# A decoder layer with a selective scan on one core: another slot table, and a head in another order

## The chip, the cores and the metric

The kernel runs on one core of a Trainium2 chip. The metric is the device time of one execution in microseconds (us). Engine names are those of the profile: PE (TensorE; PEld its weight loads), DVE (VectorE), ACT (ScalarE), POOL (GpSimd), SP (SyncE).

## The reference

The input is x, 16 sequences of 128 tokens with 512 features. The layer has three parts, each followed by a residual sum and a layer norm:

```python
deltaBC = x @ W_dbc.T + b_dbc                     # 128 + 16 + 16 columns
delta = softplus(deltaBC[..., :128] @ W_dt.T + b_dt)
deltaA = exp(delta[..., None] * A)                # 512 channels x 16 states
BX = delta[..., None] * Bmat[:, :, None, :] * x[..., None]
hs = scan of h = deltaA * h + BX over the tokens
y = einsum('blds,bls->bld', hs, Cmat) + D * x
x = layernorm(x + y)
x = layernorm(x + softmax(mask(x @ ctx.T / sqrt(512))) @ ctx)
x = layernorm(x + (sum over 8 factors of x @ factor) / sqrt(8) + bias)
```

## The kernel before

One sequence (its 128 tokens) is a tile t, 0 to 15. A **unit** is one tile, one chunk of 128 channels (c, 0 to 3) and four of the 16 states, laid side by side as 512 columns. Step i of the outer loop works on up to four tiles (lanes) at once, tile i with states 0 to 3, tile i-1 with states 4 to 7, and so on; steps 3 to 15 have 16 units, steps 0, 1, 2 have 4, 8, 12, and steps 16, 17, 18 have 12, 8, 4, together 256 units. The program is written by hand for each engine, and every engine runs its own list in order. Each list is a loop over slots k: slot k holds the engine's part of unit k, and behind it whatever other work is due in that slot. Waits are on semaphores, so an instruction whose input is late holds up all that stands behind it on its engine.

The parts of a unit: ACT makes the decays (L391, exp of delta times A, one instruction for all lanes) and the products (L403, dx times a column of B) well ahead; PE transposes four blocks of products into one of two PSUM buffers bx_ps (L492 from `unit_bx`, called bx below), which waits for the scan two units earlier; DVE scans (L784) from bx_ps into h_sb; POOL multiplies by C (L348), which was stored by DVE and SP in HBM and loaded spread over all partitions (L250); PE transposes the result back and adds it up in y_ps five slots later (`unit_y`, called y).

Two chains of other work are laid over the slots. **Projection** of tile t (`PROJECT`, from slot `project(t)`): PE multiplies x by W_dbc (L502, L505) and adds the bias (L510), ACT copies (L366, L367), PE transposes C (`ct`), DVE copies it (L696), PE forms z with its bias first (L521, L524), ACT computes abs, exp, ln (L373, L377, L381), DVE makes delta (L700), PE transposes it back (`dT`), DVE makes dx (L709). **Finish** of tile t (`FINISH`, from slot `finish(t)`, one slot into the step four after tile t's first): layer norm (DVE L718, L722, L724, POOL L327, DVE L733), transposing x1 (PE, ACT L408), scores (PE L590, L593), maximum (DVE L739, L741), exp (ACT L412), reciprocal and row factor (DVE L747, L749), normalised (ACT L417), transposed (PE, ACT L421), readout (PE L492, L610), a second norm (DVE L718 to L758, ACT L425), transposed (PE, ACT L430), the last product with the bias first (`ffn`, PE L624, L625 in four slots), a third norm (DVE L718, L768) and the store (L268). In the first 47 slots PE also sums the eight factors (`add_factor`), 32 loads of 256 KB by SP.

Before the loop stands a head: loads, the three-part split of the bias rows into bf16 (DVE L679, L682, L684), and the projection of tiles 0 and 1 written out by hand. The slots of a chain are fixed offsets:

```python
PROJECT = dict(lo=0, copy_lo=1, ct=2, copy_ct=2, z=(3, 4), store_ct=3, scale_x=3, sp_abs=5, sp_exp=5, sp_ln=6,
               softplus_end=7, dT=8, delta_x=8, load_xT=-5, load_x=-3)
def finishing(step, k):
    return [t for t in range(NT) if finish(t) + step == k]
```

## Time and profile before

| | |
|---|---|
| runs | 523.51, 523.03, 521.84 us, median 523.03 |
| profiled execution | 521.86 us, its span 520.0 us |
| granted TensorE clock, mean | 0.993 |
| busy | PE 86%, DVE 79%, ACT 78%, PEld 72%, POOL 70% of the span |

The span runs from the first to the last instruction. The busy shares are means over a head, a middle in which a step repeats, and a tail, so windows by stage say more than the page.

### The profile page before, as it was taken

What the parts mean: (1) busy time and instruction counts of PE and PEld (TensorE: products, weight loads), DVE (VectorE), ACT (ScalarE), POOL (GpSimd) and SP (SyncE); (2) the same over time, 40 slices, a digit from 0 to 9 for tenths busy, and PEclk for the clock granted to TensorE, in tenths of its full rate; (3) what the DMA queues carried; (4) which work ended last, traced back from release to release, by engine and by line L of the source; (5) the groups of instructions that cost most, each with busy time, mean ns of one, the idle gap of its engine ahead of it and who ended that gap; (6) DMA issues with size and microseconds to landing.
All of it is one profiled execution on the core that took longest, in us unless ns stands there. A gap on an engine that the chain in (4) does not pass through costs nothing.

```text
span 520.0 us, 8817 instructions
## 1 busy us (share of the span) xinstructions
PE 449.2 (86%) x3264; PEld 371.9 (72%) x3264; DVE 409.1 (79%) x573; ACT 403.1 (78%) x758; POOL 364.8 (70%) x330
## 2 busy tenths in 40 slices
PE   3858798999889989898988989998998999988876
PEld 3848798988677777777677776877777677776532
DVE  4267678798888798888888898888879898998733
ACT  1699999898879787877978787887978796877221
POOL 1166688888768686877769786877869697978311
PEclk9989999999999999999999999999999999999989
DMA  5345649471425151331525132241423121210201
GB/s 189 63 163 183 195 140 248 132 140 49 80 77 104 61 122 61 73 92 43 101 82 103 62 103 81 53 89 64 103 70 94 42 81 42 83 52 29 81 21 40
DMA packets 26268, 47.98 MB, mean 92 GB/s; under 512 B 2865, under 2 KB 3249, under 8 KB 26226
## 3 DMA queue, kind: packets, MB, share of 16 engines
q1 hardware_dynamic: 25282, 46.31, 33.1%
q10 hardware_dynamic: 944, 1.11, 0.6%
q8 instruction: 26, 0.43, 0.3%
q14 instruction: 16, 0.13, 0.1%
HBM read 43.09 MB, written 4.33 MB: 91 GB/s over the span
## 4 chain that ended last, share of the span: by engine, by line
PE 44%; DVE 27%; ACT 19%; issue 8%; DMA 3%; POOLq 0%; POOL 0%; ACTq 0%; DVEq 0%
DVE h_sb L784 18%; PE y_ps L492 9%; PE at_ps L625 8%; PE bx_ps L492 7%; ACT prod_sb L403 7%; ACT a_sb L391 5%; PE pj_ps L593 3%; DVE st_sb L718 3%; PE pj_ps L492 2%; PE at_ps L492 2%; PE pj_ps L502 2%; PE pj_ps L505 2%; PE at_ps L610 2%; PE y_ps L625 2%; DVE o_sb L768 2%
## 5 line engine op out<-in xcount | busy, mean ns | idle before, releaser
L348 POOL TENSOR_TENSOR h_sb<-h_sb,C_sb 128x512 f32<-128x512 f32 x256 | 322.9, 1281 | 69.4 <-DVE h_sb L784 68.9
L784 DVE TENSOR_TENSOR_SCAN h_sb<-a_sb,bx_ps 128x512 f32<-128x512 f32 x256 | 304.3, 1208 | 44.7 <-PE bx_ps L492 39.8
L391 ACT ACTIVATE a_sb<-delta_sb,A_sb 128x508 f32<-128x508 f32 (+3 forms) x304 | 189.2, 641 | 0.0
L403 ACT ACTIVATE prod_sb<-dx_sb,BC_sb 128x512 f32<-128x512 f32 x256 | 180.6, 711 | 2.4 <-PE bx_ps L492 2.0
L492 PE MATMUL bx_ps<-ident_sb,prod_sb 128*128 128x128 f32 x1024 | 157.9, 277 | 14.3 <-DVE h_sb L784 11.0
L492 PEld LDWEIGHTS bx_ps<-ident_sb,prod_sb 128*128 128x128 f32 x1024 | 118.6, 141 | 64.3 <-issue 36.3
L492 PE MATMUL y_ps<-ident_sb,h_sb 128*128 128x128 f32 x1024 | 154.0, 273 | 0.0
L492 PEld LDWEIGHTS y_ps<-ident_sb,h_sb 128*128 128x128 f32 x1024 | 120.7, 141 | 1.1 <-issue 1.1
L327 POOL TENSOR_TENSOR rstd_sb<-ve_sb,mhalf_sb 128x1 f32<-128x1 f32 x48 | 26.3, 549 | 65.6 <-DVE ve_sb L724 65.5
L625 PE MATMUL at_ps<-F_sb,x2T_sb 128*128 128x512 f32 x96 | 49.1, 593 | 0.0
L718 DVE BATCH_NORM_STATS2 st_sb<-at_ps 128x6 f32<-128x512 f32 x24 | 16.8, 699 | 21.8 <-PE at_ps L610 20.8
L322 POOL TENSOR_TENSOR xT_in<-xT_in,D_sb 128x512 f32<-128x512 f32 x16 | 16.6, 1040 | 16.4 <-DVE D_sb L690 10.8
L417 ACT ACTIVATE p_sb<-p_sb,rv_sb 128x128 f32<-128x128 f32 x14 | 5.6, 401 | 26.1 <-DVE rv_sb L749 26.1
L425 ACT ACTIVATE x_sb<-at_ps,nmr_sb,rstd_sb 128x512 f32<-128x512 f32 x12 | 9.3, 778 | 20.3 <-DVE nmr_sb L758 20.3
L718 DVE BATCH_NORM_STATS2 st_sb<-y_ps 128x6 f32<-128x512 f32 x24 | 16.3, 682 | 9.6 <-PE y_ps L625 5.9
L492 PE MATMUL at_ps<-ident_sb,delta_sb 128*128 128x128 f32 x132 | 20.0, 274 | 4.3 <-ACT F_sb L434 2.9
L502 PE MATMUL pj_ps<-xT_in,WdbcT_sb 128*128 128x128 f32 x120 | 16.9, 286 | 4.7 <-DMA WdbcT_sb<-in_WdbcT 4.7
L524 PE MATMUL pj_ps<-lo_sb,WdtT_sb 128*128 128x128 f32 x120 | 19.0, 284 | 0.0
L492 PEld LDWEIGHTS at_ps<-ident_sb,delta_sb 128*128 128x128 f32 x132 | 15.2, 141 | 5.1 <-ACT F_sb L434 3.4
L502 PEld LDWEIGHTS pj_ps<-xT_in,WdbcT_sb 128*128 128x128 f32 x120 | 15.4, 201 | 4.7 <-DMA WdbcT_sb<-in_WdbcT 4.7
L524 PEld LDWEIGHTS pj_ps<-lo_sb,WdtT_sb 128*128 128x128 f32 x120 | 17.9, 201 | 0.5
L412 ACT ACTIVATE p_sb<-pj_ps,nmx_sb 128x128 f32<-128x128 f32 x12 | 4.4, 367 | 16.1 <-DVE nmx_sb L741 16.1
(127 smaller groups left out, 431.6 us busy)
## 6 DMA issues: line engine op xcount, KB each, us to landing
C_sb<-c_spread SPq DMA_DIRECT2D x13, 1024.0 KB, 8.8
delta_sb<-in_factors SPq DMA_DIRECT2D x32, 256.0 KB, 3.7
xT_in<-in_xT SPq DMA_DIRECT2D x16, 256.0 KB, 8.7
x_in<-in_x SPq DMA_DIRECT2D x16, 256.0 KB, 3.0
ctxT_in<-in_ctxT SPq DMA_DIRECT2D x14, 256.0 KB, 2.7
ctx_in<-in_ctx SPq DMA_DIRECT2D x14, 256.0 KB, 2.6
out<-o_sb SPq DMA_DIRECT2D x14, 256.0 KB, 2.0
C_sb<-c_spread SPq DMA_DIRECT2D x2, 768.0 KB, 7.3
```

Of the source, the lines that this page charges most:

```text
L322: nc.gpsimd.tensor_tensor(v, v, D1_sb[:, :].rearrange("p (c a) -> p c a", a=1).to_broadcast((P, C, P)), ALU.mult).then_inc(xd_ready, 1)
L327: nc.gpsimd.tensor_tensor(rstd_sb[:, t, n:n + 1], ve_sb[:, t, n:n + 1], mhalf_sb[:, :], ALU.pow).then_inc(rstd_done[n], 1)
L348: nc.gpsimd.tensor_tensor(h, h, C_sb[:, v.i % 2, v.n, :], ALU.mult).then_inc(hc_ready, 1)
L391: nc.scalar.activation(a_sb[:, g % RA, 0:n, r, 1:], delta_sb[:, c, lanes(i)[0]:lanes(i)[-1] + 1, 1:], ACT.Exp, scale=A_sb[:, c, s:s + 1]). ...
L403: nc.scalar.activation(prod_sb[:, n % RP, r, :], dx_sb[:, j % IT, :], ACT.Copy, scale=BC_sb[:, j, s:s + 1]).then_inc(prod_ready, 1)
L492: return nc.tensor.matmul(dst, src, ident_sb[:, :], start=start, stop=True, is_transpose=True, skip_group_check=True)
L502: last = nc.tensor.matmul(bank(t)[:, 0:R], WdbcT_sb[:, c, 0:R], xT_in[:, t % RX, c, :], start=c == 0, stop=c == C - 1)
L524: last = nc.tensor.matmul(bank(t)[:, c * P:(c + 1) * P], WdtT_sb[:, c * P:(c + 1) * P], lo_sb[:, :], start=False, stop=c == C - 1, skip_gr ...
L593: last = nc.tensor.matmul(place(t).front[:, 0:P], place(t).x1T[:, c, :], place(t).ctxT[:, c, :], start=False, stop=c == C - 1)
L625: last = nc.tensor.matmul(place(t).back, place(t).x2T[:, c, :], F_sb[:, c, :], start=False, stop=c == C - 1)
L718: nc.vector.bn_stats(st_sb[:, t, n, :], src).then_inc(st_done[n], 1)
L784: nc.vector.tensor_tensor_scan(h_sb[:, k % RH, :], flat(a_sb[:, v.group % RA, v.n, :, :]), bx_ps[:, k % 2, :], 0.0, ALU.mult, ALU.add).the ...
```

## The change

- `project(t)` goes; projections of tiles 2, 3 and 4 have tables of their own (`EARLY`), the others go by `PROJECT` from the first slot of their step. `FINISH` has other offsets, and tiles 13, 14 and 15 have exceptions (`LATE`). Factor n comes three slots earlier.
- The four products of a tile's first lane are made by DVE for tiles 0 to 3 (`first_products`), straight from the PSUM bank and x, with tile 0's first chunk apart. ACT leaves those 16 out.
- The bias rows are in two tensors. The one with the B, C and delta biases (160 columns in place of 672) is split in the head, the one of the last product (512 columns) at slot 6.
- In z the bias comes last. In the head, lo no longer waits for the bias, z(0) comes before ct(0), z(1) before ct(1), tiles 0 and 1 use other PSUM banks, and PE starts with 30 small matmuls whose result is not used. The order of a few loads changes.
- The row factor is a `tensor_scalar` with rs as pointer scalar, where it was a `scalar_tensor_tensor` with rs as second tensor.

```diff
+WARM = 30
...
+PROJECT = dict(lo=12, copy_lo=13, ct=13, copy_ct=13, z0=16, z1=17, store_ct=17, scale_x=15, sp_abs=18, sp_exp=18,
+               sp_ln=19, softplus_end=20, dT=21, delta_x=21, load_xT=8, load_x=8)
+EARLY = {
+    2: dict(lo=1, copy_lo=2, ct=3, copy_ct=2, z0=4, z1=5, store_ct=4, scale_x=2, sp_abs=4, sp_exp=6, sp_ln=6,
+            softplus_end=7, dT=8, delta_x=8, load_xT=-1, load_x=0),
+    3: dict(lo=10, copy_lo=12, ct=11, copy_ct=12, z0=14, z1=14, store_ct=13, scale_x=13, sp_abs=15, sp_exp=15,
+            sp_ln=16, softplus_end=16, dT=18, delta_x=18, load_xT=5, load_x=4),
+    4: dict(lo=20, copy_lo=21, ct=23, copy_ct=23, z0=26, z1=27, store_ct=26, scale_x=23, sp_abs=27, sp_exp=28,
+            sp_ln=30, softplus_end=29, dT=31, delta_x=30, load_xT=16, load_x=17),
+}
+FINISH = dict(z1_stats=0, z1_mean=2, rstd0=1, x1_norm=3, x1T=5, x1T_copy=5, scores=6, max=6, probs=8, rv=8, pn=9,
+              pT=10, pT_copy=10, readout=11, z2_stats=11, z2_mean=12, rstd1=12, z2_shift=14, x2_norm=16, x2T=16,
+              x2T_copy=17, ffn0=18, ffn1=19, ffn2=20, ffn3=21, z3_stats=21, z3_mean=22, rstd2=23, z3_norm=25,
+              store_out=25, load_ctxT=9, load_ctx=13)
+LATE = {
+    13: dict(z2_mean=12, rstd1=12, z2_shift=14, x2_norm=15, x2T=17, x2T_copy=17, ffn0=18, max=7, rstd0=0,
+            x1_norm=3, x1T=5, x1T_copy=5, scores=6, probs=7, ffn1=20, ffn2=21, ffn3=22, z3_stats=22, z3_mean=23,
+            store_out=27),
+    14: dict(z3_mean=23, probs=9, x1T=6, store_out=23, rstd1=14, pT_copy=12),
+    15: dict(ffn1=21, ffn2=21, pn=9, readout=13, rstd2=24, rstd0=0, x2T_copy=19, probs=9, rv=9, pT=11, pT_copy=11,
+            z2_stats=12, z2_mean=13, rstd1=13, z2_shift=15, x2_norm=17),
+}
+FACTORS = (3, 42)
...
-def project(t):
-    return {0: -20, 1: -10, 2: 0, 3: 10, 4: 20}.get(t, FIRST[t - 2] + 13 if t >= 2 else 0)
-PROJECT = dict(lo=0, copy_lo=1, ct=2, copy_ct=2, z=(3, 4), store_ct=3, scale_x=3, sp_abs=5, sp_exp=5, sp_ln=6,
-               softplus_end=7, dT=8, delta_x=8, load_xT=-5, load_x=-3)
-FINISH = dict(z1_stats=0, z1_mean=1, rstd0=1, x1_norm=3, x1T=5, x1T_copy=6, scores=7, max=7, probs=9, rv=9, pn=10,
-              pT=11, pT_copy=11, readout=12, z2_stats=12, z2_mean=13, rstd1=13, z2_shift=15, x2_norm=16, x2T=17,
-              x2T_copy=18, ffn=(19, 20, 21, 22), z3_stats=22, z3_mean=23, rstd2=23, z3_norm=25, store_out=25,
-              load_ctxT=8, load_ctx=13)
...
+def project_slot(step, t):
+    return EARLY[t][step] if t in EARLY else FIRST[t - 2] + PROJECT[step]
+def finish_slot(step, t):
+    return finish(t) + LATE.get(t, FINISH).get(step, FINISH[step])
...
 def factor_slot(n):
-    return 6 + n * 42 // FP
+    return FACTORS[0] + n * FACTORS[1] // FP
+def first_by_dve(i, j):
+    return i == j and j < IT
...
+        raw_sb, rest_sb, sel_raw = prod_sb[0:KB, 3, 0, 0:NB], prod_sb[0:KB, 3, 1, 0:NB], prod_sb[0:KB, 4, 0, :]
+        ffn_raw, ffn_rest = C_sb[0:KB, 1, 2, :], C_sb[0:KB, 1, 3, :]
+        part_sb = sb("part_sb", KB, D, dt=BF16)
...
-            return at_ps if t == 1 else pj_ps
+            return y_ps[:, 3, :] if t == 1 else pj_ps[:, :]
...
+        def bc_bank(t):
+            return y_ps[:, 1 + t, :] if t < 2 else pj_ps[:, :]
...
             load_xT(0)
+            sp.dma_start(A_sb[:, :, :], A_log).then_inc(alog_in, 16)
             load_xT(1)
-            sp.dma_start(A_sb[:, :, :], A_log).then_inc(alog_in, 16)
             load_x(0)
-            sp.dma_start(mask_sb[:, :], mask).then_inc(mask_in, 16)
             load_x(1)
             load_xT(2)
+            sp.dma_start(mask_sb[:, :], mask).then_inc(mask_in, 16)
+            sp.dma_start(ffn_raw, ffn_bias_rows).then_inc(ffn_bias_in, 16)
...
             def copy_lo(t):
-                act.wait_ge(lo_ready, t + 1)
...
+                act.wait_ge(lo_ready if t < 2 else bc_ready, t + 1)
+                nc.scalar.activation(lo_sb[:, :], bank(t)[:, 0:R], ACT.Identity, bias=blo_sb[:, :]).then_inc(lo_copied, 1)
+            def copy_bc(t):
+                act.wait_ge(bc_ready, t + 1)
+                nc.scalar.activation(BC_sb[:, t, :], bc_bank(t)[:, R:R + 2 * S], ACT.Copy).then_inc(bc_copied, 1)
...
+                if first_by_dve(i, j):
+                    return
...
+            act.wait_ge(alog_in, 16)
+            nc.scalar.activation(A_sb[:, :, :], A_sb[:, :, :], ACT.Exp).then_inc(A_exp, 1)
             act.wait_ge(blo_in, 16)
             copy_lo(0)
-            act.wait_ge(alog_in, 16)
-            nc.scalar.activation(A_sb[:, :, :], A_sb[:, :, :], ACT.Exp).then_inc(A_exp, 1)
+            copy_bc(0)
             sp_abs(0)
             sp_exp(0)
             sp_ln(0)
             copy_lo(1)
+            copy_bc(1)
             act.wait_ge(A_ready, 1)
             act.wait_ge(zeroed, 1)
             for r in range(Q):
                 decays(0, r)
...
+                last.then_inc(lo_ready, 1)
+            def proj_bc(t):
+                for c in range(C):
+                    nc.tensor.matmul(bc_bank(t)[:, R:R + 2 * S], xT_in[:, t % RX, c, :], WdbcT_sb[:, c, R:R + 2 * S],
                                      start=c == 0, stop=False)
                 if t == 0:
-                    pe.wait_ge(ones_ready, 1)
                     pe.wait_ge(biases_ready, PARTS)
+                nc.tensor.matmul(bc_bank(t)[:, R:R + 2 * S], ones_sb[:, :], biases_sb[:, 0:2 * S], start=False, stop=True
+                                 ).then_inc(bc_ready, 1)
...
             def proj_z(t, chunks):
                 if 0 in chunks:
-                    pe.wait_ge(ct_copied, t + 1)
-                    nc.tensor.matmul(bank(t)[:, :], biases_sb[:, D + 2 * S:NB], sel_sb[:, :], start=True, stop=False,
-                                     skip_group_check=True)
+                    pe.wait_ge(lo_copied, t + 1)
+                    if t >= 2:
+                        pe.wait_ge(ct_copied, t + 1)
                 for c in chunks:
-                    last = nc.tensor.matmul(bank(t)[:, c * P:(c + 1) * P], WdtT_sb[:, c * P:(c + 1) * P], lo_sb[:, :],
-                                            start=False, stop=c == C - 1, skip_group_check=True)
+                    nc.tensor.matmul(bank(t)[:, c * P:(c + 1) * P], WdtT_sb[:, c * P:(c + 1) * P], lo_sb[:, :],
+                                     start=c == 0, stop=False, skip_group_check=True)
                 if C - 1 in chunks:
-                    last.then_inc(z_ready, 1)
+                    if t == 0:
+                        pe.wait_ge(sel_ready, 1)
+                    nc.tensor.matmul(bank(t), biases_sb[:, 2 * S:NB], sel_sb[:, :], start=False, stop=True,
+                                     skip_group_check=True).then_inc(z_ready, 1)
...
-                if v.c == 0:
-                    pe.wait_ge(prod_ready, Q * (n + 1))
+                if v.c == 0 and first_by_dve(v.i, v.j):
+                    pe.wait_ge(first_ready, v.j + 1)
+                elif v.c == 0:
+                    pe.wait_ge(prod_ready, products_by_act(n))
+                elif first_by_dve(v.i, v.j) and v.j == 0:
+                    pe.wait_ge(first_rest_ready, 1)
...
+            pe.wait_ge(ones_ready, 1)
+            for n in range(WARM):
+                nc.tensor.matmul(bx_ps[:, 0, 0:P], ones_sb[:, :], ones_sb[:, :], start=True, stop=True)
             pe.wait_ge(Wdbc_in, 16)
             proj_lo(0)
+            proj_bc(0)
+            pe.wait_ge(Wdt_in, 16)
+            proj_z(0, range(C))
             pe.wait_ge(ident_in, 16)
             proj_ct(0)
-            pe.wait_ge(Wdt_in, 16)
-            pe.wait_ge(sel_ready, 1)
-            proj_z(0, range(C))
             proj_lo(1)
+            proj_bc(1)
             proj_dT(0)
+            proj_z(1, range(C))
             proj_ct(1)
-            proj_z(1, range(C))
...
+            def split(raw, rest, dst, n, done):
+                for part in range(PARTS):
+                    v = raw if part == 0 else rest
+                    nc.vector.tensor_copy(part_sb[:, 0:n], v).then_inc(bias_step, 1)
+                    dve.wait_ge(bias_step, 5 * done + 2 * part + 1)
+                    rows = slice(32 * part, 32 * part + 32)
+                    nc.vector.tensor_copy(dst[rows, :], part_sb[rows, 0:n]).then_inc(biases_ready, 1)
+                    if part < PARTS - 1:
+                        nc.vector.tensor_tensor(rest, v, part_sb[:, 0:n], ALU.subtract).then_inc(bias_step, 1)
+                        dve.wait_ge(bias_step, 5 * done + 2 * part + 2)
+                        dve.wait_ge(biases_ready, PARTS * done + part + 1)
...
+            split(raw_sb, rest_sb, biases_sb, NB, 0)
...
+            def first_products(t):
...
+                for d, done in (((0, P), first_ready), ((P, D), first_rest_ready)) if t == 0 else (((0, D), first_ready),):
+                    d = slice(*d)
+                    for r in range(Q):
+                        s = Q * (t % IT) + r
+                        last = nc.vector.scalar_tensor_tensor(prod_sb[:, n % RP, r, d], bank(t)[:, d], BC_sb[:, t, s:s + 1],
+                                                              x_in[:, t % 2, d], ALU.mult, ALU.mult)
+                    last.then_inc(done, 1)
...
+                nc.vector.tensor_scalar(rv_sb[:, n], mx_sb[:, n], -BIG / 2, rs_sb[:, n], ALU.is_ge, ALU.mult
+                                        ).then_inc(rv_done, 1)
...
             copy_ct(0)
             softplus_end(0)
+            first_products(0)
+            delta_x(0)
             copy_ct(1)
-            delta_x(0)
...
+                    first_products(1)
                     delta_x(1)
...
+                if k == 6:
+                    dve.wait_ge(ffn_bias_in, 16)
+                    split(ffn_raw, ffn_rest, ffn_bias_sb, D, 1)
...
+                    if first_by_dve(t, t):
+                        first_products(t)
```

Loops call `finishing("pT", k)` and the like. The first place is DVE in the middle of a step, slots 8 to 13 of a full step, from the maximum of the scores (mx_sb) on; h_sb rows are scans, rv_sb is the row factor, o_sb the third norm, st_sb<-at_ps the readout's statistics. Before:

```order
L739 TENSOR_REDUCE mx_sb<-pj_ps 128x1
L741 TENSOR_SCALAR nmx_sb<-mx_sb 128x1
L784 SCALAR_TENSOR_TENSOR h_sb<-a_sb,bx_ps 128x512 x2
L768 TENSOR_SCALAR o_sb<-at_ps,mv_sb,rstd_sb 128x512
L747 RECIPROCAL rs_sb<-sum_sb 128x1
L749 SCALAR_TENSOR_TENSOR rv_sb<-mx_sb,rs_sb 128x1
L784 SCALAR_TENSOR_TENSOR h_sb<-a_sb,bx_ps 128x512 x3
L718 BN_STATS st_sb<-at_ps 128x6
```

With the change:

```order
L820 TENSOR_REDUCE mx_sb<-pj_ps 128x1
L822 TENSOR_SCALAR nmx_sb<-mx_sb 128x1
L864 SCALAR_TENSOR_TENSOR h_sb<-a_sb,bx_ps 128x512 x2
L828 RECIPROCAL rs_sb<-sum_sb 128x1
L830 TENSOR_SCALAR rv_sb<-mx_sb,rs_sb 128x1
L864 SCALAR_TENSOR_TENSOR h_sb<-a_sb,bx_ps 128x512
L849 TENSOR_SCALAR o_sb<-at_ps,mv_sb,rstd_sb 128x512
L864 SCALAR_TENSOR_TENSOR h_sb<-a_sb,bx_ps 128x512 x2
L799 BN_STATS st_sb<-at_ps 128x6
```

The reciprocal and the row factor stand one scan earlier and ahead of o_sb, and the statistics one scan earlier. The second place is ACT, around the second norm x_sb; a_sb rows are decays, prod_sb products, sp_sb the softplus, x2T_sb the copy that the last product waits for. Before:

```order
L425 ACTIVATE x_sb<-at_ps,nmr_sb,rstd_sb 128x512
L391 ACTIVATE a_sb<-delta_sb,A_sb 128x4x127
L403 ACTIVATE prod_sb<-dx_sb,BC_sb 128x512
L373 ACTIVATE sp_sb<-pj_ps 128x512
L377 ACTIVATE sp_sb<-sp_sb 128x512
L391 ACTIVATE a_sb<-delta_sb,A_sb 128x4x127
L403 ACTIVATE prod_sb<-dx_sb,BC_sb 128x512
L381 ACTIVATE sp_sb<-sp_sb 128x512
L430 ACTIVATE x2T_sb<-at_ps 128x512
```

With the change:

```order
L470 ACTIVATE x_sb<-at_ps,nmr_sb,rstd_sb 128x512
L434 ACTIVATE a_sb<-delta_sb,A_sb 128x4x127
L448 ACTIVATE prod_sb<-dx_sb,BC_sb 128x512
L416 ACTIVATE sp_sb<-pj_ps 128x512
L420 ACTIVATE sp_sb<-sp_sb 128x512
L475 ACTIVATE x2T_sb<-at_ps 128x512
L434 ACTIVATE a_sb<-delta_sb,A_sb 128x4x127
L448 ACTIVATE prod_sb<-dx_sb,BC_sb 128x512
L424 ACTIVATE sp_sb<-sp_sb 128x512
```

The copy x2T_sb stands one slot earlier: a decay, a product and the ln no longer come before it. The third place is DVE from the selector cast in the head to the second scan. Before:

```order
L688 CAST sel_sb<-prod_sb 96x512
L690 TENSOR_SCALAR D_sb<-D_sb 128x4
L691 MEMSET a_sb 128x48
L696 COPY ct_sb<-pj_ps 16x128
L773 TENSOR_SCALAR A_sb<-A_sb 128x64
L700 SCALAR_TENSOR_TENSOR delta_sb<-pj_ps,sp_sb 128x4x128
L696 COPY ct_sb<-at_ps 16x128
L709 TENSOR_TENSOR dx_sb<-pj_ps,x_in 128x512
L784 SCALAR_TENSOR_TENSOR h_sb<-a_sb,bx_ps 128x512
L700 SCALAR_TENSOR_TENSOR delta_sb<-at_ps,sp_sb 128x4x128
L784 SCALAR_TENSOR_TENSOR h_sb<-a_sb,bx_ps 128x512
```

With the change:

```order
L753 CAST sel_sb<-prod_sb 96x512
L755 TENSOR_SCALAR A_sb<-A_sb 128x64
L757 TENSOR_SCALAR D_sb<-D_sb 128x4
L762 COPY ct_sb<-y_ps 16x128
L766 SCALAR_TENSOR_TENSOR delta_sb<-pj_ps,sp_sb 128x4x128
L789 SCALAR_TENSOR_TENSOR prod_sb<-pj_ps,BC_sb,x_in 128x128 x4
L789 SCALAR_TENSOR_TENSOR prod_sb<-pj_ps,BC_sb,x_in 128x384 x4
L775 TENSOR_TENSOR dx_sb<-pj_ps,x_in 128x512
L762 COPY ct_sb<-y_ps 16x128
L864 SCALAR_TENSOR_TENSOR h_sb<-a_sb,bx_ps 128x512
L766 SCALAR_TENSOR_TENSOR delta_sb<-y_ps,sp_sb 128x4x128
L864 SCALAR_TENSOR_TENSOR h_sb<-a_sb,bx_ps 128x512
```

The memset is gone from here, eight pieces of tile 0's products stand ahead of dx_sb and the first scan, and the copy of C for tile 1 comes after dx_sb.

## Rows read from the trace of the kernel before

**Rows 1.** The page, busy time of each engine, share of the span, instructions.

```profile
PE 449.2 (86%) x3264; PEld 371.9 (72%) x3264; DVE 409.1 (79%) x573; ACT 403.1 (78%) x758; POOL 364.8 (70%) x330
```

**Rows 2.** Windows: stretch, its length, busy time per engine, TensorE clock, DMA share, GB/s.

```profile
0.00:23.79 23.79, 13.87 (x65) 12.52 (x66) 6.92 (x16) 8.69 (x19) 2.52 (x8) 1.00 0.39 125
23.79:73.65 49.86, 39.19 (x332) 37.30 (x331) 34.44 (x34) 49.61 (x102) 33.08 (x27) 0.97 0.57 171
73.65:124.95 51.30, 48.33 (x417) 44.98 (x414) 42.88 (x50) 47.32 (x84) 43.27 (x39) 1.00 0.60 150
124.95:391.63 266.68, 239.46 (x1764) 196.78 (x1764) 225.83 (x316) 219.03 (x396) 203.21 (x181) 1.00 0.32 81
391.63:476.33 84.70, 75.64 (x544) 61.09 (x545) 78.20 (x108) 67.09 (x130) 70.96 (x64) 1.00 0.22 63
476.33:520.00 43.67, 32.76 (x150) 19.28 (x148) 20.85 (x53) 11.37 (x30) 11.80 (x15) 0.96 0.12 42
```

**Rows 3.** Waits, 225 to 254.62 us (one step): who waited, us, times, longest.

```profile
ACT p_sb L417 <- DVE rv_sb L749: 2.1, 1, 2.1
...
DVE st_sb L718 <- PE at_ps L610: 2.0, 1, 2.0
...
ACT x_sb L425 <- DVE nmr_sb L758: 1.8, 1, 1.8
```

**Rows 4.** Timeline, same step: start, duration, operation, [idle before <-releaser].

```profile
234.15 0.68 DVE L749 SCALAR_TENSOR_TENSOR rv_sb<-mx_sb,rs_sb 128x1 f32<-128x1 f32 x1
...
234.75 3.43 DVE L784 TENSOR_TENSOR_SCAN h_sb<-a_sb,bx_ps 128x512 f32<-128x512 f32 x3
...
236.94 1.06 PE L502 MATMUL pj_ps<-xT_in,WdbcT_sb 128*128 128x128 f32 x8
...
239.15 1.02 PE L610 MATMUL at_ps<-ctx_in,pT_sb 128*128 128x512 f32 x2
...
249.66 0.57 ACT L430 ACTIVATE x2T_sb<-at_ps 128x512 f32<-128x512 f32 x1
...
250.28 0.39 PE L624 MATMUL at_ps<-biases_sb,ones_sb 96*128 96x512 bf16 x1 [1.25 <-ACT x2T_sb L430]
...
252.68 1.02 PE L625 MATMUL at_ps<-F_sb,x2T_sb 128*128 128x512 f32 x2
...
253.54 0.60 PE L492 MATMUL bx_ps<-ident_sb,prod_sb 128*128 128x128 f32 x4
...
253.98 0.60 PE L492 MATMUL y_ps<-ident_sb,h_sb 128*128 128x128 f32 x4
...
254.18 1.22 DVE L784 TENSOR_TENSOR_SCAN h_sb<-a_sb,bx_ps 128x512 f32<-128x512 f32 x1 [0.37 <-PE bx_ps L492]
```

**Rows 5.** Timeline: a small DVE operation beside a GpSimd one.

```profile
230.69 1.28 POOL L348 TENSOR_TENSOR h_sb<-h_sb,C_sb 128x512 f32<-128x512 f32 x1
...
230.90 0.15 DVE L741 TENSOR_SCALAR nmx_sb<-mx_sb 128x1 f32<-128x1 f32 x1
...
232.31 2.50 POOL L348 TENSOR_TENSOR h_sb<-h_sb,C_sb 128x512 f32<-128x512 f32 x2 [0.34 <-DVE h_sb L784]
```

**Rows 6.** Timeline of the head, and one row of the DMA issues up to 30 us.

```profile
6.56 0.51 DVE L679 CAST part_sb<-prod_sb 96x672 bf16<-96x672 f32 x1 [6.56 <-DMA prod_sb<-in_bias_rows]
...
10.55 0.33 DVE L682 COPY biases_sb<-part_sb 32x672 bf16<-32x672 bf16 x1
...
15.07 0.60 ACT L373 ACTIVATE sp_sb<-pj_ps 128x512 f32<-128x512 f32 x1 [3.16 <-PE pj_ps L524]
...
23.79 1.22 DVE L784 TENSOR_TENSOR_SCAN h_sb<-a_sb,bx_ps 128x512 f32<-128x512 f32 x1 [3.41 <-PE bx_ps L492]
...
prod_sb<-in_sel_rows ACTq DMA_DIRECT2D x1, 192.0 KB, 7.7
```

**Rows 7.** Timeline of the tail, two operations on the last token tile.

```profile
495.73 1.16 PE L593 MATMUL y_ps<-delta_sb 128*128 128x128 f32 x8
...
501.10 0.15 DVE L747 RECIPROCAL rs_sb<-sum_sb 128x1 f32<-128x1 f32 x1
```

175 lines of the change are left out of this document (80 added, 95 removed).

## The prediction

> **What bounds the kernel now.** I read the page first [rows 1]: PE is busy 86% of the span, DVE and ACT near 79%. No engine is full, so waits between engines set the time, not one engine's work. The windows by stage come next [rows 2], cut at the starts of scans. They show four stages. The head runs to the first scan at 23.79 us. In steps 0 to 2, ACT is busy 49.61 of 49.86 us, so it is the bound there. Steps 3 and 4 take 51.30 us with PE busy 48.33. Steps 5 to 13 take 266.68 us, nine equal steps of 29.63, with PE at 90%. Behind them the load falls. The waits of one such step [rows 3] and its timeline [rows 4] tell where the rest of 29.63 us goes.
>
> PE's own list for a full step, at the spacing of its instructions: a block of four transposes takes 0.44 us (253.54 to 253.98), one 512-column product 0.86 (252.68 to 253.54), projection and readout together 3.07 (236.94 to 239.15, and 0.86 more) [rows 4]. With 32 blocks for bx and y, about five more blocks, scores at 1.24 and four last products, it is about 25.2 us. DVE's list, 16 scans at 1.12 us (three in a row take 3.43, the last of them 1.2) and some fifteen operations of 0.1 to 0.7, is about 24.2. ACT is busy 219.03/9 = 24.3. So 4.4 us of a step are waits that PE cannot hide.
>
> In the step shown they are these. The row factor is late: reciprocal and factor stand behind a scan and o_sb, and the factor itself takes 0.68 us; ACT waits 2.1 for it, and PE behind ACT for the transposed probabilities. DVE waits 2.0 for the readout. ACT waits 1.8 for the second norm's shift, and PE 1.25 before the last product, since ACT does decay, product, softplus and ln between x_sb and x2T_sb [rows 3, 4].
>
> **The change, part by part.** *Slots in the full steps.* I walk one step with the new lists and the rows' own durations. Time 0 is bx of slot 3. The last product's first piece follows y at 0.88; then PE runs without a gap to bx of slot 8 at about 10.3, with one short wait: the transpose of x1 at 6.87 waits for dx (DVE has scan, delta, x1 and scan in front, so dx is done at 6.83). Scores are in at 9.05 and the maximum at 10.4. DVE scans slot 8 at 10.95 and slot 9 at 12.27, and by then the probabilities are exponentiated, so the row factor is out at 13.8. ACT, which reaches that place at 13.3, waits 0.5 instead of 2.1. The transposed probabilities follow at 14.4 in PE's list without a wait. The bx of slot 12 waits for the scan of slot 10 until 14.9, projection and readout run from 15.8 to 18.9, and the readout's statistics start at 19.1; DVE has come there at 17.8 and waits 1.3 instead of 2.0. From there DVE is the chain: the scan of slot 13 at 19.7, then 14, 15, and the shift is out at 23.5, as ACT arrives. PE takes x2T after z at 25.4, ACT copies it at 26.8, which lets the last product start at 27.4. PE comes to that product at 26.7 + 0.88 = 27.6, without a wait. Bx of the next slot 3 is at 26.7, so a step takes 26.7 in place of 29.63. Nine steps: -26.3 us.
>
> What moves with it: rstd0 is asked of POOL one slot ahead of DVE's mean, so POOL's multiply of slot 2 waits until about 3.0. Y of slot 2 is due at 8.6, which covers it; without that cover PE would wait up to 1.2. SP's loads of the next x and context keep four slots or more before use, and the load of C waits for POOL as before. I cost both at nothing.
>
> *Row factor.* Its 0.68 us end at 234.83, and the POOL multiplies beside it at 234.81 [rows 4, 5]; it waited for POOL. I take 0.16 for the new form, because the maximum's scaling is also a tensor_scalar of one column from SBUF to SBUF, lies wholly inside a POOL multiply and takes 0.15 [rows 5]. The bounds are 0.16 and 1.3 (a whole multiply). The Trainium skill, "SBUF — State Buffer", section "Who interferes with whom", says that a VectorE operation in a two-port mode blocks against GpSimd, and "Advanced Engine Details and Errata", "Mode Summary", has SBUF to SBUF operations in such a mode. By that the new form could stall like the old one, which the rows of one column do not show. That case is rival A.
>
> *Last steps.* Steps 14 to 17's start (391.63 to 476.33, 84.70 us) have the same finish chain with less and less projection, and DVE busy 78.20. I take 2.7 and 2.0 for steps 14 and 15 and 1.8 for the next two: -6.5 (bounds -2 and -9).
>
> *Tail.* 43.67 us, PE busy 32.76. The last tile's scores start at 495.73, its reciprocal only at 501.10 [rows 7], behind the statistics of tile 13. The new order keeps these ahead, but the row factor of tile 13 comes before the last scan. I take -3 (bounds +1 and -6).
>
> *Head.* Now z(0) is ready at 15.07 because the bias split runs from 6.56 to 10.88, 4.3 us, and lo, C and z follow in a row [rows 6]. With lo free of the bias, the selector rows become the last input. They landed at 2.62 + 7.7 = 10.3; they now come behind the identity but with 190 KB less in front, so 10.7, then cast 0.42 and the product 0.6: z at 11.8, 3.3 earlier. To delta and its transpose it is as before; then DVE has tile 0's products, 0.7 and 1.9, dx 0.67 and a copy 0.28 before the first scan, which I put at 18.8: -5 (bounds -2 and -8). The 30 matmuls run from 1 us on, while PE has nothing; if they last beyond 4.7 they delay lo, which has 4 us to spare before z.
>
> *Steps 0 to 2.* Twelve products leave ACT here, at 0.61 spacing: -7.3, so ACT's list is 42.3. DVE takes them at 0.6 and the split of 512 columns, 4.3 x 512/672 = 3.3 [rows 6]: 34.44 + 7.2 + 3.3 = 44.9. So DVE becomes the bound, and with some waits I take 46.9: -3 (bounds +2 and -6). The split now runs beside POOL's multiplies. The Trainium skill, "SBUF — State Buffer", section "Who interferes with whom", says two-input SBUF operations on VectorE block against GpSimd, which the 0.68 us of the row factor agrees with; by it the five large pieces would cost up to one multiply each, 6 us, half of it covered.
>
> *Steps 3 and 4.* PE is the bound, with the factors; finish 0 gains as above in its first half only: -1.7 (bounds 0 and -4; the factor loads have less time to land).
>
> The sum: -5 -3 -1.7 -26.3 -6.5 -3 = -45.5. The profiled execution took 521.86, so 476.4; it is 1.2 under the median of the runs, 523.03. Against that median I forecast 477.5 us.
>
> **The rivals.** *A: the row factor still stalls.* It would meet the multiply of slot 9 and cost about 1.1 us of the chain from slot 9 to 12 in each of some 12 steps: +13, 490. For it: the same operands in SBUF. Against it: [rows 5].
>
> *B: the waits move rather than go.* My step leaves only 1.5 us over PE's list, where the kernel before had 4.4. In-order lists that meet within 0.2 us at three places (x1's transpose, pT, the last product) may miss each other in turn. With half of the saving lost, 28.2 a step, nine steps and their followers give +16: 493.
>
> *C: slower.* ACT is held by instructions that are now placed earlier. Its list is 24.3, so its waits before came to 5.3 a step. The copies of x1 and x2 stand one slot earlier, each directly behind PE work of the same slot. If ACT arrives first at both and the other waits stay, decays come late to the next chunk's scan, and the step is 24.3 + 5.3 + 2.6 = 32.2. It decides from 5.3 us of ACT waits a step on. Twelve steps at +2.6 against -13 elsewhere: 523 + 31 - 13 = 541. Against it: in the walk ACT waits under 2.5.
>
> *D: head and start give nothing* (DVE takes what ACT loses, or the factor loads bound it): +8, 485. This lies within the forecast's own range.
>
> **How the numbers follow.** My forecast with D in it has 0.72 and gives 466 to 488 by the bounds above; A has 0.08, B 0.14, C 0.05, no change at all 0.01. For 8 in 10 I take 466 to 496, which holds the first three but for their edges. A measurement here can tell 0.3%, 1.6 us, from no change. Faster: 0.94; same: 0.01; slower: 0.05. The likeliest case gives 477.5.
>
> **What would show it.** In the profile of the changed kernel: scans of the same slot in successive steps 26.7 us apart (29.63 refutes the walk); PE's wait before the last product gone and DVE's for the readout near 1.3; the row factor at 0.16 while POOL is busy; first scan near 18.8; ACT with gaps in steps 0 to 2 and DVE the fullest there. If the row factor's row shows 0.6 or more, it is A. If ACT is idle over 5 us a step with scans waiting for decays, it is C.

## The result, and the profile after

The changed kernel takes 501.94 us (median of 504.12, 504.28, 499.75, 499.56) where the kernel before took 522.52 beside it: ratio 0.9604, 95% interval 0.954 to 0.9669. It is faster, but 24 us short of the forecast, and outside its range. The profiled execution took 504.12 us, 27.7 more than the 476.4 of my sum. The page, with the granted clock (PEclk) and PE's busy tenths in 40 slices:

```profile
PE 458.0 (91%) x3294; PEld 385.8 (77%) x3294; DVE 415.1 (83%) x601; ACT 394.5 (79%) x742; POOL 364.9 (73%) x330
...
PE   8875979798999999999999999999999999989785
...
PEclk9977979899999999999999999999999999999789
```

The kernel before had 86% for PE [rows 1]; now 91%. Part of that is no work but slowness: the clock row has dips at the start and at the end. The windows of the changed kernel, cut at scans as in [rows 2], steps 0 to 2 and 3 to 4 apart:

```profile
0.00:20.52 20.52, 18.00 (x95) 16.31 (x96) 7.55 (x25) 7.44 (x16) 2.52 (x8) 1.00 0.45 134
20.52:79.03 58.51, 45.80 (x336) 43.99 (x335) 45.40 (x55) 42.23 (x90) 32.48 (x27) 0.82 0.54 161
79.03:134.03 55.00, 49.46 (x412) 46.27 (x411) 43.70 (x52) 47.15 (x84) 43.55 (x39) 0.97 0.52 127
134.03:377.20 243.17, 234.71 (x1766) 197.10 (x1765) 221.19 (x316) 219.45 (x396) 203.31 (x181) 1.00 0.34 89
377.20:457.02 79.82, 75.41 (x547) 61.27 (x546) 76.28 (x108) 67.57 (x131) 69.76 (x63) 1.00 0.24 67
457.02:502.30 45.28, 34.61 (x148) 20.90 (x146) 21.00 (x52) 10.68 (x29) 13.27 (x16) 0.89 0.11 41
```

| stage, us | before | forecast | after | miss |
|---|---|---|---|---|
| head | 23.79 | 18.8 | 20.52 | +1.7 |
| steps 0 to 2 | 49.86 | 46.9 | 58.51 | +11.6 |
| steps 3, 4 | 51.30 | 49.6 | 55.00 | +5.4 |
| steps 5 to 13 | 266.68 | 240.4 | 243.17 | +2.8 |
| steps 14 to 17 | 84.70 | 78.2 | 79.82 | +1.6 |
| tail | 43.67 | 40.7 | 45.28 | +4.6 |

The middle came as walked, 27.02 us a step for 26.7. Steps 0 to 4 got 12.4 us slower than before instead of 4.7 faster, and the tail longer. In steps 0 to 2 no engine is full (PE 45.80, DVE 45.40 and ACT 42.23 of 58.51 us; ACT was 49.61 of 49.86 [rows 2]), so nothing there is bound by one engine's list. PE's waits from 20 to 134 us:

```profile
PE pj_ps L538 <- DVE delta_sb L766: 7.2, 3, 5.2
PE at_ps L538 <- DMA delta_sb<-in_factors: 3.4, 2, 1.9
PE pj_ps L548 <- DMA xT_in<-in_xT: 3.2, 1, 3.2
```

The longest, 5.2 us, seen in the timeline (one PE wait with what stands ahead of it on DVE):

```profile
37.02 1.22 DVE L864 TENSOR_TENSOR_SCAN h_sb<-a_sb,bx_ps 128x512 f32<-128x512 f32 x1 [2.46 <-ACT a_sb L434]
...
38.16 0.40 DVE L740 CAST part_sb<-C_sb 96x512 bf16<-96x512 f32 x1
...
38.32 1.37 POOL L388 TENSOR_TENSOR h_sb<-h_sb,C_sb 128x512 f32<-128x512 f32 x1 [2.40 <-DVE h_sb L864]
38.59 1.25 DVE L743 COPY ffn_bias_sb<-part_sb 32x512 bf16<-32x512 bf16 x1
...
42.42 0.28 DVE L743 COPY ffn_bias_sb<-part_sb 32x512 bf16<-32x512 bf16 x1
...
43.87 0.67 DVE L766 SCALAR_TENSOR_TENSOR delta_sb<-pj_ps,sp_sb 128x512 f32<-128x512 f32 x1
...
44.59 1.11 PE L538 MATMUL pj_ps<-ident_sb,delta_sb 128*128 128x128 f32 x4 [5.21 <-DVE delta_sb L766]
...
45.50 1.06 PE L538 MATMUL at_ps<-ident_sb,delta_sb 128*128 128x128 f32 x4
...
46.35 1.06 PE L538 MATMUL bx_ps<-ident_sb,prod_sb 128*128 128x128 f32 x4
```

The split of the last product's bias holds DVE from 38.16 to 42.70 us; then a scan, then delta of tile 2, for which ln was ready at 40.80. PE stands still until then, and after the wait a block of four takes 0.85 us (45.50 to 46.35) where it takes 0.44 in [rows 4]: the granted clock of 40 to 45 us reads 0.65 and of 45 to 50 us 0.67, a mix of full speed and of its lower level, 1.2 of 2.4 GHz. The Trainium skill, "TensorE: Matmul & The Clock Gate", section "HAM oscillation — how this bites in real kernels", has a kernel whose TensorE waits for a load in each round and runs what follows at half clock, so that it pays for the wait and once more behind it. The trace agrees, with the 0.85 for 0.44 us, here behind a wait for DVE. The same follows the waits of 1.3 and 1.5 us at 27 and 29 us (0.54 at 30 to 35) and of 3.2 at 68 us (0.50 at 70 to 75).

A full step of the changed kernel (answers to [rows 4]):

```profile
245.37 0.58 ACT L475 ACTIVATE x2T_sb<-at_ps 128x512 f32<-128x512 f32 x1
...
246.19 0.38 PE L678 MATMUL at_ps<-ffn_bias_sb,ones_sb 96*128 96x512 bf16 x1
...
259.01 0.21 DVE L830 TENSOR_SCALAR rv_sb<-mx_sb,rs_sb 128x1 f32<-128x1 f32 x1
...
259.25 0.40 ACT L462 ACTIVATE p_sb<-p_sb,rv_sb 128x128 f32<-128x128 f32 x1 [0.46 <-DVE rv_sb L830]
...
264.61 0.70 DVE L799 BATCH_NORM_STATS2 st_sb<-at_ps 128x6 f32<-128x512 f32 x1 [1.32 <-PE at_ps L663]
```

The row factor takes 0.21 beside a GpSimd multiply (257.75 to 260.27), ACT waits 0.46 for it, DVE 1.32 for the readout (walk: 0.5 and 1.3), and PE's last product (246.19) starts without a wait.

### The profile page after: what moved, and what is told of

It reads as the page before. It is cut to its first block, busy times and chain, and to the rows that moved or that the text cites. A ratio compares the mean times of both kernels' runs of the same rounds, so it can differ in the third digit from the quotient of the medians.

```text
span 502.3 us, 8909 instructions
## 1 busy us (share of the span) xinstructions
PE 458.0 (91%) x3294; PEld 385.8 (77%) x3294; DVE 415.1 (83%) x601; ACT 394.5 (79%) x742; POOL 364.9 (73%) x330
## 4 chain that ended last, share of the span: by engine, by line
PE 59%; DVE 25%; DMA 8%; issue 4%; ACT 2%; POOL 1%; ACTq 0%; SPq 0%; POOLq 0%; DVEq 0%
DVE h_sb L864 17%; PE y_ps L538 13%; PE bx_ps L538 13%; PE at_ps L679 8%; PE at_ps L538 4%; DMA delta_sb<-in_factors 3%; PE pj_ps L538 3%; PE pj_ps L646 3%; PE pj_ps L548 3%; PE pj_ps L571 2%; PE pj_ps L554 2%; DMA xT_in<-in_xT 2%; DVE st_sb L799 2%; PE at_ps L663 2%; DMA prod_sb<-in_sel_rows 2%
## 5 line engine op out<-in xcount | busy, mean ns | idle before, releaser
L538 PE MATMUL bx_ps<-ident_sb,prod_sb 128*128 128x128 f32 x1024 | 159.6, 279 | 12.9 <-DVE h_sb L864 11.5
L448 ACT ACTIVATE prod_sb<-dx_sb,BC_sb 128x512 f32<-128x512 f32 x240 | 170.4, 713 | 0.7 <-PE bx_ps L538 0.7
L538 PEld LDWEIGHTS bx_ps<-ident_sb,prod_sb 128*128 128x128 f32 x1024 | 121.5, 143 | 61.7 <-issue 35.2
L367 POOL TENSOR_TENSOR rstd_sb<-ve_sb,mhalf_sb 128x1 f32<-128x1 f32 x48 | 26.3, 548 | 58.9 <-DVE ve_sb L805 57.9
L799 DVE BATCH_NORM_STATS2 st_sb<-at_ps 128x6 f32<-128x512 f32 x24 | 16.7, 696 | 20.1 <-PE at_ps L663 14.1
L538 PE MATMUL at_ps<-ident_sb,delta_sb 128*128 128x128 f32 x128 | 22.2, 301 | 3.4 <-DMA delta_sb<-in_factors 3.4
L453 ACT ACTIVATE x1T_sb<-pj_ps 128x512 f32<-128x512 f32 x12 | 7.2, 597 | 20.1 <-PE pj_ps L538 20.1
L548 PE MATMUL pj_ps<-xT_in,WdbcT_sb 128*128 128x128 f32 x120 | 18.0, 298 | 3.5 <-DMA xT_in<-in_xT 3.2
L538 PEld LDWEIGHTS at_ps<-ident_sb,delta_sb 128*128 128x128 f32 x128 | 17.2, 158 | 4.3 <-DMA delta_sb<-in_factors 3.8
L416 ACT ACTIVATE sp_sb<-pj_ps 128x512 f32<-128x512 f32 x15 | 9.0, 597 | 11.0 <-PE pj_ps L576 11.0
L538 PE MATMUL pj_ps<-ident_sb,delta_sb 128*128 128x128 f32 x60 | 10.3, 298 | 7.2 <-DVE delta_sb L766 7.2
```

The costliest lines, as they stand in the source:

```text
L367: nc.gpsimd.tensor_tensor(rstd_sb[:, t, n:n + 1], ve_sb[:, t, n:n + 1], mhalf_sb[:, :], ALU.pow).then_inc(rstd_done[n], 1)
L448: nc.scalar.activation(prod_sb[:, n % RP, r, :], dx_sb[:, j % IT, :], ACT.Copy, scale=BC_sb[:, j, s:s + 1]).then_inc(prod_ready, 1)
L538: return nc.tensor.matmul(dst, src, ident_sb[:, :], start=start, stop=True, is_transpose=True, skip_group_check=True)
L548: last = nc.tensor.matmul(bank(t)[:, 0:R], WdbcT_sb[:, c, 0:R], xT_in[:, t % RX, c, :], start=c == 0, stop=c == C - 1)
L799: nc.vector.bn_stats(st_sb[:, t, n, :], src).then_inc(st_done[n], 1)
```

## The experiments

Stages are read from the profiled execution of each, at the same scans as above. In every descendant of the changed kernel but a1, steps 5 to 13 took 243.1 to 243.2 us and steps 14 to 17 from 79.5 to 79.9. One start is not the same from one execution to the next even with the same code: the tail's fill (t1) changes nothing ahead of 450 us, and its step 5 starts at 131.69, not 134.03. So below 2.5 us a single profile does not tell. In g2 and the three below that change only its head or its tail's table, step 5 starts at 121.21 (g2), 121.24 (h0), 121.09 (h1) and 122.12 (l0).

| kernel | first scan | steps 0-2 | steps 3, 4 | step 5 starts | tail | median | ratio |
|---|---|---|---|---|---|---|---|
| changed | 20.52 | 58.51 | 55.00 | 134.03 | 45.28 | 501.94 | 0.960 |
| e1 late split | 21.26 | 53.00 | 56.15 | 130.41 | 43.7 | 498.51 | 0.955 |
| e2 fill | 20.86 | 53.56 | 54.99 | 129.41 | 42.8 | 497.36 | 0.955 |
| e3 early loads | 21.45 | 53.71 | 54.60 | 129.76 | 41.35 | 499.22 | 0.957 |
| e4 factors at 6 | 21.23 | 50.81 | 52.53 | 124.57 | 44.1 | 494.48 | 0.949 |
| c1 these four, tail fill | 21.17 | 48.11 | 56.55 | 125.83 | 44.5 | 495.45 | 0.950 |
| g1 GpSimd split, factors at 6 | 21.59 | 48.32 | 52.79 | 122.70 | 44.1 | 490.76 | 0.939 |
| g2 g1 with early loads | 21.12 | 47.39 | 52.70 | 121.21 | 42.93 | 488.89 | 0.936 |
| r1 g2, factors at 3 | 21.05 | 49.06 | 55.00 | 125.11 | 45.3 | 496.23 | 0.951 |
| r2 g2, DVE split at 6 | 21.54 | 51.85 | 52.78 | 126.17 | 46.7 | 493.78 | 0.945 |
| f1 changed, ACT products | 21.46 | 57.54 | 55.03 | 134.03 | 41.37 | 502.22 | 0.961 |
| p1 g2, ACT products | 20.93 | 53.88 | 52.72 | 127.53 | 41.4 | 494.44 | 0.948 |

**The four suspects of the start, one at a time.** e1 moves the split, in pieces, into slots 32 to 36, e2 fills PE's waits with unused matmuls, e3 loads tile 4 earlier, e4 puts the factors back. Each diff shows its main lines.

```diff
 e1
+SPLIT_AT = 32
...
-        ffn_raw, ffn_rest = C_sb[0:KB, 1, 2, :], C_sb[0:KB, 1, 3, :]
+        ffn_raw, ffn_rest = x1_sb[0:KB, :], o_sb[0:KB, :]
...
-                if k == 6:
-                    dve.wait_ge(ffn_bias_in, 16)
-                    split(ffn_raw, ffn_rest, ffn_bias_sb, D, 1)
+                if SPLIT_AT <= k <= SPLIT_AT + 4:
+                    ffn_piece(k - SPLIT_AT)
...
 e2
+            def fill(bank, n):
+                for _ in range(n):
+                    nc.tensor.matmul(bank[:, 0:P], ones_sb[:, :], ones_sb[:, :], start=True, stop=True)
...
+                if k == 20:
+                    fill(y_ps[:, 3, :], 40)
...
+                if k == 2:
+                    fill(at_ps, 30)
...
+                if k == 8:
+                    fill(y_ps[:, 3, :], 45)
 e3
-            sp_ln=30, softplus_end=29, dT=31, delta_x=30, load_xT=16, load_x=17),
+            sp_ln=30, softplus_end=29, dT=31, delta_x=30, load_xT=10, load_x=10),
 e4
-FACTORS = (3, 42)
+FACTORS = (6, 42)
```

> The changed kernel with the split of the last product's bias (eight DVE operations, 4.5 us in one block at slot 6) moved to slots 32 to 36, one or two operations a slot, its rows kept in x1_sb and o_sb. Theory S (the block at slot 6 delays delta of tile 2 from about 40 to 43.87 us, PE waits 5.2 us for it and falls to half its clock): the scan of unit 7 comes 4 to 5 us earlier, step 1 takes 18 to 19 us in place of 23.06, PE's wait before the transposes of delta shrinks to under 1.5 us and its clock stays high there, and the whole comes to 495 to 498. Rival R (the start is bound by PE's clock and the factor loads, the split fills idle DVE time): less than 1.5 us gained, 500 to 502.

Step 1 took 17.52 us for 23.06, and PE's wait for delta fell from 5.2 to 2.2 us, so S names the cost of that step rightly; but step 3, into which the split moved, became 29.81 for 28.50, and of the gain 3.6 us were left by step 5. The total, 498.51, lies between the two ranges.

> The changed kernel with bf16 matmuls of 128 columns whose result is not used: 30 in slot 2 ahead of the transpose of C of tile 2, 45 in slot 8 ahead of the transposes of delta of tile 2, 40 in slot 20 ahead of the projection of tile 4, the three places where PE waits and then runs at a granted clock of about 0.5. They take 0.06 to 0.11 us each, so 2 to 5 us a place, in time in which PE waited 1.3 to 1.5, 5.2 and 3.2 us. Theory K (the half clock behind each wait is what lengthens the start): the granted clock reads 1.00 at 31 to 35, 45 to 48 and 70 to 75 us, and the time falls by 4 to 7 us, to 495 to 498. Rival S (the waits themselves are the cost and PE has time to spare behind them): the clock rises but the time moves by less than 1.5 us, 500 to 503, or it grows where the fill overruns the wait.

With the 30 and the 40 the clock reads 1.00 from 20 to 40 and from 50 to 85 us. The 45 last 2.7 us, less than the wait; PE still waits 2.7 us and the clock reads 0.63 and 0.69 from 40 to 50. Step 2 falls from 25.12 to 21.87. So the clock has a share of its own: step 5 starts 4.6 us earlier, of which up to 2.3 can be chance.

> The changed kernel with the loads of xT and x of tile 4 issued at slot 10 instead of 16 and 17 (on SP's queue ahead of five factor loads). Theory L (PE's wait of 3.2 us for xT at 68 us and the half clock for 5 to 9 us behind it come from a load queued behind factor loads): the wait is gone, step 2's and 3's start move 3 to 5 us earlier, total 497 to 499. Rival: the factor loads behind it come later in their turn and PE waits for those instead, so the total moves by under 1.5 us, 500 to 502.5.

The wait for xT is gone and step 2 is 22.27, nearly as short as with the fill. The rest is within what one start differs from another.

> The changed kernel with the first factor added at slot 6 as in the kernel before, not at slot 3; all 32 spread as before. Theory F (the earlier factors make PE wait 1.5 us for the first load at slot 3 and add PE work to the stretch that then runs at half clock): steps 0 and 1 get 1.5 to 3 us shorter, total 498 to 500. Rival (PE has the same factors to add anyway before slot 47, and they now crowd step 3): step 1 gets shorter by under 1 us and step 3 or 4 longer by as much, total 501 to 503.

I expected 1.5 to 3 us; step 5 starts 9.5 us earlier. Steps 1, 2 and 3 take 3.1, 3.8 and 3.2 less; the wait for xT is gone without any change of the loads. Both theories fall as to size. By the medians, e4 alone of the four is clear of the changed kernel: the interval of its ratio is 0.9471 to 0.9505, where those of e1, e2 and e3 (0.952 to 0.9585, 0.9513 to 0.9587, 0.9527 to 0.9605) overlap the changed kernel's. What these three do is read from their profiles.

**Together, and the split where an engine is idle.**

> The changed kernel with the four start edits and the tail's fill together: factors from slot 6, the split at slots 32 to 36, loads of tile 4 at slot 10, unused matmuls at slots 2, 8 (30) and 20 (10) and in the tail. Theory (clock and late delta are separate costs, partly the same microseconds): scan of step 5 at 120 to 122 us in place of 134.03, tail 42, total 487 to 490. Rival (the factors' work of PE bounds steps 1 to 4 whatever stands around it): scan of step 5 at 124 as with the factors alone, total 491 to 494.

No better than the factors alone, as the rival had it, if not for its reason. Step 3 shows the likely cause: it takes 29.30 us, where e4 has 25.31, with DVE busy 26.17 us for 20.43 and PE waiting 3.1 us for scans. So g1 gives the split to GpSimd in the head:

```diff
             scale_x(0)
+            ffn_split([0])
             scale_x(1)
+            ffn_split([1, 2])
```

> The changed kernel with the first factor at slot 6 and the split of the last product's bias made by GpSimd between the head's multiplies and its first unit, where it idles about 5 us, so that neither DVE at slot 6 nor DVE in step 3 has it. Theory (the split and the factors are two separate costs): step 1 near 16 as in the run with everything, step 3 near 25.3 as with the factors alone, scan of step 5 at 120 to 122, total 489 to 491. Rival (GpSimd needs much more than 8 us for the eight operations and becomes what unit 0 waits for, or what is gained in step 1 is lost before step 5): scan of step 5 at 124 or later, total 493 to 496.

> As the run before it, with the loads of xT and x of tile 4 at slot 10 in place of 16 and 17. Theory: with the factors at slot 6 PE no longer waits for xT of tile 4, so this changes nothing, within 1 us of the run before it. Rival: with step 1 four us shorter the load is late again, and the early load gives 2 to 4 us.

GpSimd needs 6.0 us for the eight operations and is done by 21.2 us, before unit 0's multiply at 22.49. Step 1 takes 17.43 us in g1 and 16.10 in g2, step 3 25.57 and 25.48: the theory of g1 held, its scan of step 5 0.7 us above the range. The windows of g2, first scan to step 3 and to step 5:

```profile
21.12:68.51 47.39, 38.75 (x324) 36.59 (x325) 41.34 (x48) 42.65 (x91) 32.18 (x27) 0.96 0.67 184
68.51:121.21 52.70, 48.96 (x422) 45.70 (x421) 43.71 (x51) 46.52 (x83) 43.59 (x40) 1.00 0.59 146
```

47.39 us is near what my sum had for steps 0 to 2 (46.9), now at a clock of 0.96. That agreement is in part luck: the sum had the split in DVE's list, which here has none, and no engine is full (ACT 42.65, DVE 41.34 of 47.39 us). g2 beats both kernels by a clear margin: 488.89 us, ratio 0.9356 (0.9331 to 0.9382). The early loads give 1.5 us at the start of step 5, less than chance can; l0, with the same start, has 17.34 us for step 1, as g1 has.

**Each put back alone.**

> The version with split on GpSimd and early loads, but the first factor at slot 3 again. Theory (the factors from slot 3 make PE wait for their loads and take its slack in steps 1 to 3, so that it waits in other places and its clock falls): scan of step 5 at 125 to 129 in place of 121.21, total 493 to 497. Rival (they only hurt together with the late delta): scan of step 5 within 1.5 us of 121.2, total 488 to 491.

> The version with factors from slot 6 and early loads, but the split on DVE at slot 6 again. Theory (the block of 4.5 us delays delta of tile 2 by 3 to 4 us whatever the factors do): step 1 takes 19.5 to 20 us in place of 16.1, scan of step 5 at 124.5 to 125, total 492 to 494. Rival (it hurts only with the early factors): scan of step 5 within 1.5 us of 121.2, total 488 to 491.

Both theories held, r2's stage times being about 1 us above its ranges, and both ratios (0.9481 to 0.9535, 0.9419 to 0.948) are clear of g2's. Factors from slot 3 cost 3.9 us by step 5, the split at slot 6 costs 5.0 (step 1: 20.68 for 16.10). Together, and with the late loads, they cost 134.03 - 121.21 = 12.8. The parts, with 1.5 for the loads, come to 10.4; the 2.4 left are no more than one start differs from another (t1's would leave 0.1), so it is not shown that they cost more together. What the runs do show of the pair is the load of xT: PE waits 3.2 us for it with late loads and factors from slot 3, not with early loads (e3) nor with factors from slot 6 (e4, g1). The same edit in the kernel before:

```diff
 before.py
-    return 6 + n * 42 // FP
+    return 3 + n * 42 // FP
```

> The kernel before with one edit: the first factor at slot 3 in place of 6. Theory F2 (factors at slot 3 wait for their load and push PE into its low clock, whatever stands around them): steps 0 to 3 get 2 to 6 us longer, total 524 to 528. Rival F3 (the harm comes only with a PE that the new head and early projections leave without slack; here ACT bounds steps 0 to 2): under 1 us, 521 to 523.

522.28 us beside 522.15, ratio 0.9998 (0.9974 to 1.0023): F3 by the total. Its stages qualify that. Step 1, in which ACT is full, stays (16.00 for 15.81 us) where g2 loses 2.0. But step 3 gets 3.0 us longer here too (27.93 for 24.97, with a wait of 2.8 us for a factor's load for 1.5), as from g2 to r1 (28.50 for 25.48). Step 2 makes up for part of it (22.28 for 23.94, a step that took 25.23 in b1 with the same start), and step 5 starts at 125.50 for 124.95. That a late PE costs nothing beside a full ACT is thus seen in step 1; why step 2 gets shorter is not shown.

**The first products.** f1 gives them back to ACT in the changed kernel, p1 in g2.

```diff
 def first_by_dve(i, j):
-    return i == j and j < IT
+    return False
...
```

> The changed kernel with the sixteen first products of tiles 0 to 3 made by ACT again (in the head for tile 0), the split of the bias left at slot 6. Theory P (the products are worth little here, since ACT idles 20 us between the first scan and that of step 3): the first scan comes about 0.5 us earlier or later, step 2 changes by under 1 us, the total is within 2 us of the changed kernel, 500 to 504. Rival Q, my forecast's sum (ACT bounds the start, twelve products are 7.3 us of it): plus 3 to 7, 505 to 509.

> The version with factors from slot 6, split on GpSimd and early loads, and the sixteen first products made by ACT again. Theory P2 (with the late delta gone ACT becomes the bound of steps 0 to 2, as my forecast had it): steps 0 to 2 take 50 to 53 us in place of 47.4, total 492 to 496. Rival P0 (ACT has slack here even so): within 1 us of the version with DVE's products, 488 to 490.

In the changed kernel the products on DVE are worth nothing; step 5 starts at 134.03 in both. In g2 they are worth 6.3 us by step 5 and 5.6 in the median (494.44 for 488.89). My term was 7.3 us off ACT's list: near in size, and hidden in the changed kernel, where PE waits 5.2 us for the delta behind the split whoever makes the products. Not all of the 6.3 need be ACT's list: p1's first 50 us have ACT at 44.91 and PE's clock at 0.80, and PE waits there up to 2.0 us for ACT's copies and products.

```profile
21.00:71.00 50.00, 41.65 (x292) 39.60 (x291) 30.65 (x30) 44.91 (x94) 29.90 (x24) 0.80 0.58 164
```

**The row factor.** a1 puts the old form into the changed kernel, b1 the new form into the kernel before.

```diff
 a1 (b1 the other way round)
-                nc.vector.tensor_scalar(rv_sb[:, n], mx_sb[:, n], -BIG / 2, rs_sb[:, n], ALU.is_ge, ALU.mult
+                nc.vector.scalar_tensor_tensor(rv_sb[:, n], mx_sb[:, n], -BIG / 2, rs_sb[:, n], ALU.is_ge, ALU.mult
```

> The changed kernel with the row factor as the scalar_tensor_tensor of the kernel before, nothing else. Theory (the two-tensor form waits for GpSimd and takes 0.6 to 0.7 us or more where the new one takes 0.21, and lies on the chain from the maximum to the readout): a step takes 27.5 to 28.1 us in place of 27.02, total plus 6 to 13 us. Rival (the slots have taken it off the chain, ACT waited 0.5 us for it): less than 0.2 us a step, plus 0 to 2.

> The kernel before with one edit: the row factor as a tensor_scalar with the pointer scalar. Theory (the two-tensor form waits for GpSimd, which here costs 0.68 in place of 0.21 us and lies on the chain that ACT and PE wait for): a full step takes 29.1 to 29.3 us in place of 29.63, total minus 4 to 7. Rival (ACT's list between the second norm and x2T_sb takes up what comes earlier): a step moves by under 0.15 us, total minus 0 to 2.

a1: 512.71 us, a step takes 28.08 for 27.02. b1: 516.94, ratio 0.9885 (0.9854 to 0.9917), a step takes 29.16 for 29.63. Both theories held. The sixteen instructions of L830 in a1 (minimum, median, maximum in ns), and one in its timeline:

```profile
L830 DVE SCALAR_TENSOR_TENSOR rv_sb<-mx_sb,rs_sb x16: 160/1277/1285, 122.3 to 493.4; 128x1 f32<-128x1 f32 x16
...
261.46 2.52 POOL L388 TENSOR_TENSOR h_sb<-h_sb,C_sb 128x512 f32<-128x512 f32 x2 [0.24 <-DVE h_sb L864]
...
262.71 1.28 DVE L830 SCALAR_TENSOR_TENSOR rv_sb<-mx_sb,rs_sb 128x1 f32<-128x1 f32 x1
```

It starts as GpSimd's second multiply starts, and ends with it, 1.28 us for one column; in the kernel before it came in the middle of one and took 0.68 [rows 4]. In b1 and in the changed kernel the new form takes 0.212 to 0.216 each time. The Trainium skill, "SBUF — State Buffer", section "Who interferes with whom", says that an instruction with two SBUF inputs waits for a GpSimd instruction that reads; the trace agrees, with 1.28 us. The rest of a step's 2.6 us comes from the slots: 29.63 to 28.08 with the old form in both, 1.55 us; the form then gives 1.06 on the new slots but 0.47 on the old.

**The tail, its table, and the head.** t1 puts 8 to 12 unused matmuls ahead of each PE step of tiles 14 and 15 and ahead of tile 13's last product; l0 empties `LATE` in g2; h0 sets `WARM = 0` in g2; h1 sets it to 33 and adds 4 and 10 such matmuls before z of tile 0 and its bias product.

> The changed kernel with unused bf16 matmuls of 128 columns only behind the last scans: 8 to 12 ahead of each step of tiles 13, 14 and 15 at which PE waits (transpose of x1, scores, transposed probabilities, last product). Theory K (the tail is long because PE, idle for a third of 465 to 472, runs at half clock from 472 to 482): the clock reads 1.00 through the tail, and it goes from 45.28 to about 42 us; the total falls by 3, to about 499. The run of the early loads had the same tail at full clock by chance, in 41.35. Rival (the tail's chains of DVE, ACT and POOL set it): no more than 1 us gained, and a loss where the fill stands ahead of ready work.

> The same version with the table of exceptions for tiles 13, 14 and 15 empty. Theory L1 (the gain of steps 14 to 17 comes with the full steps' table, the exceptions serve the tail alone): steps 14 to 17 within 0.5 us of 79.8, the tail 2 to 4 us longer than 42.95, total 491 to 493. Rival L2 (the exceptions do nothing): total within 1 us, 488 to 490.

> The same version without the 30 unused matmuls at the start. Theory W0 (they gain nothing: with them the eight matmuls of the first projection take 2.07 us, as in the kernel before that had none): the first scan and the total within 0.5 us, 488 to 490. Rival: PE's speed in the head comes later without them, first scan 1 to 2 us later, 490 to 491.

> The same version with 33 unused matmuls at the start, 4 ahead of z of tile 0 and 10 ahead of its bias product, so that PE has no gap from 1 to 12 us. Theory W1 (PE's slow matmuls in the head are due to its gaps): the eight matmuls of a projection fall from 2.07 to near 1.06 us somewhere before 12 us and the first scan comes 1 to 3 us earlier. Rival W2 (the gaps are not the reason, or the head is bound by loads and the softplus chain): eight matmuls still take about 1.9 to 2.1 us up to 17 us and the first scan moves by under 0.5 us.

The tail of t1 is 44.5 us, its median 500.36: the fill keeps the clock up at first but it reads 0.80 and 0.85 later, and theory K gets 0.8 us where it wanted 3. What the clock is worth there is seen better without fill. Tails with the same instructions, of the changed kernel and of h0, cut at the same distances from the last step's scan:

```profile
457.02:471.97 14.95, 12.89 (x84) 9.60 (x83) 10.59 (x22) 4.90 (x15) 9.99 (x10) 0.99 0.17 57
471.97:481.97 10.00, 8.84 (x28) 5.73 (x27) 2.19 (x9) 2.57 (x8) 0.55 (x1) 0.51 0.06 22
481.97:502.30 20.33, 12.88 (x40) 5.57 (x38) 8.22 (x22) 3.20 (x6) 2.74 (x5) 1.00 0.10 39
```

```profile
444.25:459.20 14.95, 12.88 (x87) 9.59 (x84) 10.69 (x22) 4.91 (x15) 10.01 (x10) 1.00 0.16 54
459.20:469.20 10.00, 7.63 (x32) 3.84 (x30) 4.30 (x17) 2.56 (x8) 1.19 (x3) 1.00 0.08 26
469.20:485.60 16.40, 10.25 (x33) 4.72 (x33) 6.01 (x15) 3.21 (x6) 2.10 (x4) 0.93 0.12 48
```

To 14.95 us they are alike, PE busy 12.89 and 12.88. Then the one has a clock of 0.51 for 10 us and ends at 45.28, the other reads 1.00 there (0.93 in its last stretch, which ends without work for PE) and ends at 41.35, as e3, f1 and p1 do to 0.02. What decides between them the trace does not show. l0: steps 14 to 17 take 79.52 us in place of 79.83, so their gain is the full steps' table's (L1); the median is 2 us above g2's (490.84), but its tail (44.2) has 5 us at 0.50, so what the exceptions give the tail stays open.

h0: first scan at 20.94, total 488.38: the 30 matmuls gain nothing (W0). h1: with three matmuls more, and no gap behind them, PE does get faster, the eight matmuls from 4.49 take 1.63 and the next eight 0.98 (2.08 and 1.75 in g2); but then it waits for W_dt, and z and the next projection are slow again:

```profile
0.99 3.70 PE L708 MATMUL bx_ps<-ones_sb 96*128 96x128 bf16 x33 [0.99 <-POOL ones_sb L355]
4.49 1.63 PE L569 MATMUL pj_ps<-xT_in,WdbcT_sb 128*128 128x128 f32 x8
5.95 0.98 PE L575 MATMUL y_ps<-WdbcT_sb,xT_in 128*128 128x32 f32 x8
...
8.62 1.77 PE L592 MATMUL pj_ps<-lo_sb,WdtT_sb 128*128 128x128 f32 x8 [1.39 <-DMA WdtT_sb<-in_WdtT]
...
12.51 1.91 PE L569 MATMUL y_ps<-xT_in,WdbcT_sb 128*128 128x128 f32 x8
```

The first scan stays at 20.90, for the selector rows (their cast starts at 11.41) are what z waits for. So W2 stands for the first scan, and W1 could not be tried whole, since the gap ahead of z stayed. Its median, 487.07, is the lowest of all, but its interval (0.9291 to 0.9363) and g2's overlap.

## Why the prediction was wrong

- **Full steps: right.** 23.5 us for 26.3. The walk named the waits and their sizes, and its times can be followed in the step shown, counted from bx of slot 3 (245.32): the transpose of x1 at 6.99 us (walk 6.87), bx of slot 12 at 15.08 (14.9), the readout's statistics at 19.29 (19.1), the shift at 23.70 (23.5). The 0.3 us a step are lost in such pieces. Rival A, the row factor that stalls, did not occur: the new form took 0.21 us all sixteen times (0.16 forecast). Its price was right, 1.1 forecast, 1.06 measured in a1. B (28.2 a step) and C (ACT short of time) did not occur: ACT waits 2.6 us in the step shown.
- **Steps 0 to 2: the step that failed.** "44.9 ... and with some waits I take 46.9: -3 (bounds +2 and -6)". I added up DVE's list and took its sum for the time. The split's 3.3 us are one block of 4.5 in front of a delta for which PE waits 5.2 us (2.2 where the split is not there, g2), and the list did not show who waits. Without the split there, and with the factors from slot 6 (g2), the stage takes 47.39; r2 and r1 price the two at 5.0 and 3.9 us by step 5. What the split pays beside GpSimd, up to 6 us by my working, was not it: one copy met a multiply and took 1.25 us for 0.28, and GpSimd's next multiply, at 44.03, came behind the block. My +2 was no bound: a sum of busy times bounds a stage from below only, and the stage came 8.65 us over before.
- **Steps 3 and 4: wrong sign.** "finish 0 gains ...: -1.7 (bounds 0 and -4; the factor loads have less time to land)". The parenthesis named a cause, costed at nothing: with factors from slot 3 these steps take 55.00 us (r1), from slot 6 52.70 (g2), and the factors cost 3.9 us by step 5 together with what they do in step 1. Even so g2 needs 3.1 us more than forecast. What takes them was not tried, but the gain from finish 0 had little room: finish 0 begins in step 4, which took 26.33 us in the kernel before, less than the 26.7 that I walked for a full step, and takes 27.22 in g2.
- **PE's clock: missing from the sum.** [rows 2] had 0.97 to 1.00 ahead of the tail, with ACT's full list as the bound of steps 0 to 2. I took ACT's load away, and did not ask what a wait of PE's costs then. In steps 0 to 2 the clock reads 0.82 in the changed kernel and 0.96 in g2.
- **Head: mechanism right, size off.** z was ready at 12.15 (forecast 11.8). Then delta's transposes wait for the projection of tile 1, to 15.44, and the eight small products take 3.23 us where I had 2.6: 20.52 for 18.8.
- **Rival D named both causes and mispriced them.** It had "DVE takes what ACT loses, or the factor loads bound it" at +8, that is head and start gaining nothing. By step 5 the changed kernel lost 9.1 us (134.03 for 124.95), so the time fell outside the range that was to hold D.
- **Steps 14 to 17: source right, size off.** -4.9 for -6.5; l0 gives it to the full steps' table.
- **Tail: size off, by the clock.** -3 forecast; 41.35 at full clock would be -2.3, inside the bounds, though the tail before had a clock of 0.96 [rows 2], so part of that is clock too. The profiled execution had 3.9 us more.

Of the miss of 27.7 us, 12.8 by step 5 are the split, the factors and the loads (up to 2.4 of it chance), 3.9 the tail's clock. That is 16.7. The rest is spread and was not taken apart: 3.1 in steps 3 and 4, 2.8 in the full steps, 2.3 in the head (as in g2), 1.6 in steps 14 to 17, 1.1 in steps 0 to 2 and the tail at full clock.

## What to carry to other kernels

When work moves from a full engine to one with room, look up for every block that is added who waits for what stands behind it, and cut the block or give it to an engine that is idle at that moment: 4.5 us on DVE at slot 6 cost 5.0 us, while the same work on GpSimd in the head was done 1.3 us before GpSimd's first multiply. Where an engine stops being the bound, small delays of the next one, which cost little before, can come out at full price, and a gain can stay hidden behind another wait; so an edit must be tried again after the other (factors three slots earlier: 0.6 us by step 5 in the kernel before, 3.9 in g2; products on DVE: 0 in the changed kernel, 6.3 in g2).

## What was not expected of the hardware

- A one-column operation with two SBUF tensors took from 0.16 to 1.285 us depending on where it meets GpSimd's multiply, and 0.21 in the pointer form. The 32x512 bf16 copy of the split took 1.25 us beside a multiply and 0.28 alone.
- PE's clock fell behind waits of only 1.3 and 1.5 us with little work around them (PE busy 2.16 of 5 us at 25 to 30), and in the tail it fell or not with the same instructions: four profiled executions (e3, f1, p1, h0) kept it at 0.99 or more for the first 25 us and took 41.35 to 41.37 us, the changed kernel's took 45.28. It may be why four runs of the changed kernel spread over 4.7 us: the mean clock was 0.966 and 0.964 in the two of 504 us, 0.973 in the two under 500.
- In the head the granted clock reads 1.00, yet eight matmuls take 2.07 us, twice the 1.06 of later ones; the row says nothing there, the durations do.
